# Attention output products in plain float32 instead of three split passes

## The diff under test

Four products change their form: Wo of self attention ("wo") and Wo of cross attention ("xo"), each for both rows. Their weights are no longer split, and neither are the attention outputs that they multiply. ScalarE copies the folded self-attention output as float32 into x32 (which later holds the transposed state of the same row), and the cross-attention output is read as VectorE wrote it (on). TensorE makes one plain float32 matmul of 512 columns for each slice, in place of three fp32r passes. Two waits are new, since buffers are shared for longer: the transposed state of row j is copied into x32 after the self output product of row j, and the second row's normalised cross output after the first row's output product. Eight half-tile instructions for the weights (four on ScalarE, four on VectorE) go away, and those on the attention outputs: two subtractions of 128x448, four copies and four subtractions of 128x224.

```diff
@@ -48,7 +48,8 @@
 
 SLOT = {"wk": 7, "wv": 1, "ctx0": 2, "xk": 3, "ctx1": 4, "wo": 6, "xv": 5, "xo": 0, "f0": 1, "f1": 3, "f2": 6, "f3": 2, "f4": 7, "f5": 4,
         "f6": 5, "f7": 0, "g0": 1, "g1": 3, "g2": 6, "g3": 2}
-SPLITS = list(SLOT)
+PLAIN = ("wo", "xo")
+SPLITS = [name for name in SLOT if name not in PLAIN]
 SLOTS = 8
 
 
@@ -98,9 +99,9 @@
         "k_ready ks_done q_ready qraw_done qf_ready qs_done v_ready v_done "
         "ck_ready ck_done cv_ready cv_done "
         "sc_ready mx_done sub_done exp_done sum_done rtotal_done norm_done pt_ready pt_done av_ready oraw_done "
-        "of_ready ot_hi_done ot_lo_done y1_ready x1_done "
+        "of_ready ot_done y1_ready x1_done "
         "cq_ready q2_done cs_ready clip_done cexp_done cav_ready "
-        "rz_done on_done bo_done cot_hi cot_lo y2_ready ystats_done yaggr_done ysc_step yg_done xb_done x2_done "
+        "rz_done on_done bo_done y2_ready ystats_done yaggr_done ysc_step yg_done xb_done x2_done "
         "mask_step rs_step gamma_done rows_ready rsilu_done rhf_done turned ht_done hd_ready odd_done near_step "
         "fly_step hid_hi_done hid_lo_done y3_ready out_ready out_done").split()
 
@@ -124,7 +125,7 @@
 
         s = {n: sem(n) for n in SEMS}
         x_in = [sem(f"x_in_{j}") for j in range(NB)]
-        arrived = {(n, h): sem(f"in_{n}_{h}") for n in SPLITS + ["xq"] for h in range(2)}
+        arrived = {(n, h): sem(f"in_{n}_{h}") for n in SPLITS + ["wo", "xo", "xq"] for h in range(2)}
         wq_in = [sem(f"in_wq_{c}") for c in range(KC)]
 
         slots = [[sb(f"slot{n}_{part}", [P, KC * D], F32R) for part in ("hi", "lo")] for n in range(SLOTS)]
@@ -406,9 +407,12 @@
                 pe.matmul(bank[6 + j][:, 0:QT], fold_v[:], oraw[:, j], start=True, stop=True).then_inc(s["of_ready"], 1)
 
             def self_output(j, out):
-                split_ready("wo")
-                pe.wait_ge(s["ot_lo_done"], j + 1)
-                rows("wo", j, out[0:T, :]).then_inc(s["y1_ready"], 1)
+                for half in range(2):
+                    pe.wait_ge(arrived["wo", half], 16 * KC)
+                pe.wait_ge(s["ot_done"], j + 1)
+                for c in range(KC):
+                    last = plain_rows("wo", x32[:, c, j * T:(j + 1) * T], c, out[0:T, :], c == 0, c == KC - 1)
+                last.then_inc(s["y1_ready"], 1)
 
             def cross_scores(n):
 
@@ -438,16 +442,21 @@
                                          e2[:, n % 2, h, mt * T:(mt + 1) * T], start=first and mt == 0, stop=done, skip_group_check=True)
                 last.then_inc(s["cav_ready"], 1)
 
+            def plain_rows(name, rows, c, out, start, stop):
+
+                w = raw[SLOT[name]][:].rearrange("p (c d) -> p c d", c=KC)
+                return pe.matmul(out, rows, w[:, c], start=start, stop=stop, skip_group_check=True)
+
             def cross_output(j):
 
-                w, out = weight("xo"), out_bank(j, 0)[0:T, :]
-                split_ready("xo")
+                out = out_bank(j, 0)[0:T, :]
+                for half in range(2):
+                    pe.wait_ge(arrived["xo", half], 16)
                 pe.wait_ge(s["bo_done"], j + 1)
                 pe.matmul(out[:, QT:D], ones[0:1, :], bo[0:1, QT:D], start=False, stop=False, skip_group_check=True)
                 for c in range(KC):
-                    pe.wait_ge(s["cot_lo"], 2 * j + c // 2 + 1)
-                    last = three_pass(pe, out, both(xt, slice(None), c, slice(j * T, (j + 1) * T)), both(w, slice(None), c),
-                                      False, c == KC - 1, skip_group_check=True)
+                    pe.wait_ge(s["on_done"], 2 * j + c // 2 + 1)
+                    last = plain_rows("xo", on[:, c // 2, c % 2], c, out, False, c == KC - 1)
                 last.then_inc(s["y2_ready"], 1)
 
             def up_rows(p, kcs):
@@ -619,7 +628,7 @@
             def split_hi(name, half):
 
                 src, hi, _ = halves(name, half)
-                act.wait_ge(arrived[name, half], 16 * KC if name in ROW_PARTS else 16)
+                act.wait_ge(arrived[name, half], 16)
                 act.activation(hi, src, ACT.Copy).then_inc(s["split_hi"], 1)
 
             def own_x_hi(j):
@@ -671,11 +680,12 @@
 
             def outputs_hi(j):
                 act.wait_ge(s["of_ready"], j + 1)
-                act.activation(xt[0][:, :, j * T:(j + 1) * T], bank[6 + j][:, 0:QT].rearrange("p (c t) -> p c t", c=KC),
-                               ACT.Copy).then_inc(s["ot_hi_done"], 1)
+                act.activation(x32[:, :, j * T:(j + 1) * T], bank[6 + j][:, 0:QT].rearrange("p (c t) -> p c t", c=KC),
+                               ACT.Copy).then_inc(s["ot_done"], 1)
 
             def rows_turned(j):
                 act.wait_ge(s["xt_ready"], NB + j + 1)
+                act.wait_ge(s["y1_ready"], j + 1)
                 act.activation(x32[:, :, j * T:(j + 1) * T], bank[6][:, 0:QT].rearrange("p (c t) -> p c t", c=KC),
                                ACT.Copy).then_inc(s["x32_done"], 1)
 
@@ -691,10 +701,6 @@
                 for h in range(HQ):
                     act.wait_ge(s["cs_ready"], HQ * n + h + 1)
                     act.activation(e2[:, n % 2, h], bank[h][0:KP, 0:QT], ACT.Exp, scale=SCALE).then_inc(s["cexp_done"], 1)
-
-            def cross_out_hi(j, p):
-                act.wait_ge(s["on_done"], 2 * j + p + 1)
-                act.activation(xt[0][:, 2 * p:2 * p + 2, j * T:(j + 1) * T], on[:, p], ACT.Copy).then_inc(s["cot_hi"], 1)
 
             def output_bias(j):
 
@@ -775,14 +781,9 @@
                     outputs_raw(0)
                 if u == 5:
                     outputs_hi(0)
-                if u == 6:
-                    split_hi("xo", 0)
-                    split_hi("xo", 1)
                 pt_copy(u)
                 if u == 0:
                     exp(3)
-                if u in (0, 1):
-                    split_hi("wo", u)
                 if u in (2, 4):
                     exp(u + 2)
                 if u in (3, 5):
@@ -808,9 +809,7 @@
             split_hi("f3", 0)
             cross_query(1, bank[6])
             split_hi("f3", 1)
-            cross_out_hi(0, 0)
             output_bias(0)
-            cross_out_hi(0, 1)
             cross_exp(3)
             cross_exp(4)
             cross_exp(5)
@@ -819,9 +818,7 @@
 
             act.activation(fence_act[:], ones[0:1, 0:1], ACT.Silu)
             split_hi("f4", 0)
-            cross_out_hi(1, 0)
             output_bias(1)
-            cross_out_hi(1, 1)
             split_hi("f4", 1)
             for p in range(len(ITEMS)):
                 if p == TS - 1:
@@ -902,11 +899,6 @@
                     dve.wait_ge(s["norm_done"], u - 1)
                 dve.reciprocal(rtotal[:, u % 2], total[:, u % 2]).then_inc(s["rtotal_done"], 1)
 
-            def outputs_lo(j):
-                dve.wait_ge(s["ot_hi_done"], j + 1)
-                dve.tensor_tensor(xt[1][:, :, j * T:(j + 1) * T], bank[6 + j][:, 0:QT].rearrange("p (c t) -> p c t", c=KC),
-                                  f32(xt[0][:, :, j * T:(j + 1) * T]), ALU.subtract).then_inc(s["ot_lo_done"], 1)
-
             def add_self(j, src):
                 dve.wait_ge(s["y1_ready"], j + 1)
                 dve.tensor_tensor(x[:, j], src[0:T, :], x[:, j], ALU.add).then_inc(s["x1_done"], 1)
@@ -925,12 +917,9 @@
                 total, values = (out_bank(j, i)[:, 2 * p * T:2 * (p + 1) * T].rearrange("p (h t) -> p h t", h=2) for i in range(2))
                 dve.reciprocal(rz[:, p], total).then_inc(s["rz_done"], 1)
                 dve.wait_ge(s["rz_done"], 2 * j + p + 1)
+                if j:
+                    dve.wait_ge(s["y2_ready"], j)
                 dve.tensor_tensor(on[:, p], values, rz[:, p], ALU.mult).then_inc(s["on_done"], 1)
-
-            def cross_out_lo(j, p):
-                dve.wait_ge(s["cot_hi"], 2 * j + p + 1)
-                part = slice(2 * p, 2 * p + 2), slice(j * T, (j + 1) * T)
-                dve.tensor_tensor(xt[1][:, part[0], part[1]], on[:, p], f32(xt[0][:, part[0], part[1]]), ALU.subtract).then_inc(s["cot_lo"], 1)
 
             def delta_statistics(j):
                 dve.wait_ge(s["y2_ready"], j + 1)
@@ -1036,8 +1025,6 @@
             invert_total(2)
             split_lo("ctx1", 1)
             invert_total(3)
-            split_lo("wo", 0)
-            split_lo("wo", 1)
             from_maximum(4)
             from_maximum(5)
             invert_total(4)
@@ -1046,7 +1033,6 @@
             from_maximum(6)
             from_maximum(7)
             invert_total(6)
-            outputs_lo(0)
             invert_total(7)
             split_lo("xv", 1)
 
@@ -1064,14 +1050,11 @@
             dve.wait_ge(s["wide_in"], 48)
             add_self(0, bank[4])
             statistics(1, 0)
-            split_lo("xo", 0)
             apply(1, 0)
             context_values(0, bank[5])
-            split_lo("xo", 1)
             context_values(1, bank[4])
             split_lo("f0", 0)
             context_values(2, bank[5])
```

(5 more changed lines are left out.)

## The program it belongs to

```python
# x: (16, 112, 512), context: (16, 375, 512), all float32, 16 heads of 32
def self_attention(x, Wq, Wk, Wv, Wo, Wdown, Wup):
    q_r, k_r, v_r = (heads(x @ W.T) @ Wdown for W in (Wq, Wk, Wv))
    attn = softmax(q_r @ k_r.T / sqrt(32))
    y = (attn @ v_r) @ Wup
    return merge(y) @ Wo.T                      # output product 1

def cross_attention(h, ctx, mask, Wq, bq, Wk, bk, Wv, bv, Wo, bo, gamma, beta, rs):
    q, k, v = h @ Wq.T + bq, ctx @ Wk.T + bk, ctx @ Wv.T + bv
    scores = clip(where(attend, clip(q @ k.T / sqrt(32), -50, 50), -10000), -50, 50)
    delta = merge(softmax(scores) @ v) @ Wo.T + bo   # output product 2
    delta = clip(rs, 0, 0.3) * delta
    return layernorm(delta) * gamma + beta

def ffn(h, W1, W2, W3):                         # hidden width 2048
    return walsh_hadamard(silu(h @ W1.T) * (h @ W3.T)) @ W2.T

x = x + self_attention(layernorm(x), ...)
x = x + cross_attention(layernorm(x), ctx, mask, ...)
x = x + ffn(layernorm(x), ...)
```

## The kernel as it stood

| | us |
|---|---|
| median of 3 runs | 198.34 |
| the profiled execution, whole | 198.25 |
| its span on the slowest core | 195.9 |
| TensorE busy (PE) | 188.5 (96%) |
| VectorE busy (DVE) | 139.5 (71%) |
| ScalarE busy (ACT) | 99.0 (51%) |
| GpSimd busy (POOL) | 23.3 (12%) |

### Its profile

The page is one execution under the profiler, slowest core; times in us unless marked ns, Lnnn a source line. Parts: engine busy times, 40 slices in busy tenths (PEclk is TensorE's granted clock), DMA queues, the critical chain, the costliest instruction groups (busy, mean ns, idle before and its releaser), DMA issues.

```text
span 195.9 us, 3599 instructions; the slowest of 8 cores (193.8 to 195.9 us)
## 1 busy us (share of the span) xinstructions
PE 188.5 (96%) x1434; PEld 150.5 (77%) x1434; DVE 139.5 (71%) x258; ACT 99.0 (51%) x183; POOL 23.3 (12%) x40
## 2 busy tenths in 40 slices
PE   8689999999999999999999999999999899999994
PEld 8589877988777788778777677777777677777773
DVE  1393358999975744979497798888787888798202
ACT  0465555876682742565464653457667474714000
POOL 1300000561156000610002100300000000000000
PEclk9979999999999999999999999999999999999999
DMA  4999889999405000870469000500799000000101
GB/s 133 228 253 311 232 188 222 308 299 255 142 12 207 3 0 0 201 231 3 134 207 294 14 0 3 214 2 0 236 289 324 13 0 0 0 3 0 47 0 47
DMA packets 9891, 24.76 MB, mean 126 GB/s; under 512 B 1943, under 2 KB 3447, under 8 KB 9876
## 3 DMA queue, kind: packets, MB, share of 16 engines
q1 hardware_dynamic: 9348, 24.45, 42.6%
q10 hardware_dynamic: 528, 0.10, 0.3%
HBM read 24.08 MB, written 0.46 MB: 125 GB/s over the span
## 4 chain that ended last, share of the span: by engine, by line
PE 86%; DVE 5%; ACTq 3%; ACT 3%; issue 1%; POOL 0%; DVEq 0%; POOLq 0%
PE bank L86 20%; PE bank L88 19%; PE bank L87 19%; PE bank L350 4%; PE bank L338 3%; PE bank L433 3%; PE bank L421 3%; PE bank L477 3%; PE bank L437 3%; PE bank L392 2%; DVE slot_lo L854 2%; ACTq L741 2%; PE bank L340 2%; PE bank L471 2%; DVE stage L926 2%; ACTq L742 2%
## 5 line engine op out<-in xcount | busy, mean ns | idle before, releaser
L854 DVE TENSOR_TENSOR slot_lo<-raw,slot_hi 128x1024 fp32r<-128x1024 f32 (+1 forms) x40 | 48.8, 1235 | 10.7 <-ACT slot_hi L623 10.6
L623 ACT ACTIVATE slot_hi<-raw 128x1024 fp32r<-128x1024 f32 (+1 forms) x40 | 40.6, 1030 | 3.9 <-DMA raw<-in_wk 2.2
L86 PE MATMUL bank<-slot_hi,xt_hi 128*112 128x512 f32 x88 | 38.4, 437 | 0.2 <-DVE slot_lo L854 0.2
L88 PE MATMUL bank<-slot_hi,xt_lo 128*112 128x512 f32 x88 | 34.6, 394 | 0.0
L87 PE MATMUL bank<-slot_lo,xt_hi 128*112 128x512 f32 x88 | 34.5, 393 | 0.0
L86 PE MATMUL bank<-slot_hi 128*128 128x376 f32 (+1 forms) x56 | 21.2, 379 | 0.1
L87 PE MATMUL bank<-slot_lo,slot_hi 128*128 128x376 f32 (+1 forms) x56 | 20.2, 361 | 0.0
L88 PE MATMUL bank<-slot_hi,slot_lo 128*128 128x376 f32 (+1 forms) x56 | 20.1, 360 | 0.0
L88 PEld LDWEIGHTS bank<-slot_hi,xt_lo 128*112 128x112 f32 x88 | 15.3, 174 | 5.0
L86 PEld LDWEIGHTS bank<-slot_hi,xt_hi 128*112 128x112 f32 x88 | 15.4, 174 | 3.9 <-DVE slot_lo L854 0.4
L87 PEld LDWEIGHTS bank<-slot_lo,xt_hi 128*112 128x112 f32 x88 | 15.4, 176 | 3.2
(11 more groups left out here) (117 smaller groups left out, 324.0 us busy)
## 6 DMA issues: line engine op xcount, KB each, us to landing
raw<-in_f SPq DMA_DIRECT2D x16, 512.0 KB, 6.2
raw<-in_g SPq DMA_DIRECT2D x8, 512.0 KB, 5.9
raw<-in_ctx SPq DMA_DIRECT2D x4, 375.0 KB, 9.2
raw<-in_wq SPq DMA_DIRECT2D x4, 256.0 KB, 7.1
raw<-in_wk SPq DMA_DIRECT2D x2, 512.0 KB, 9.5
raw<-in_wv SPq DMA_DIRECT2D x2, 512.0 KB, 10.9
raw<-in_xk SPq DMA_DIRECT2D x2, 512.0 KB, 7.8
raw<-in_wo SPq DMA_DIRECT2D x8, 128.0 KB, 7.0
```

Of the source, the lines that this page charges most:

```text
L86: pe.matmul(out, w[0], m[0], start=start, stop=False, **kind)
L88: return pe.matmul(out, w[1], m[0], start=False, stop=stop, **kind)
L623: act.activation(hi, src, ACT.Copy).then_inc(s["split_hi"], 1)
L854: dve.tensor_tensor(lo, src, f32(hi), ALU.subtract).then_inc(s["split_lo"], 1)
```

## Measured

The edit cost 2.0% of the run time.

The changed kernel took 202.27 us (median of 4 runs, 201.12 to 202.91) against 198.22 us for the kernel before on the same chip; the ratio is 1.0197 with a 95% interval of 1.016 to 1.0235. It is slower by 4.05 us. In a later call the same two kernels took 200.16 and 198.42 us, a ratio of 1.0109 (1.007 to 1.0149).

What follows compares the result with a forecast made beforehand. TensorE was taken as the limit from about 28 us, busy for 96% of the span. 198.34 us plus 2.2 for four longer output products less 0.1 for removed splits gave 200.4 us, range 199.5 to 201.1.

Steps and rivals of the forecast that it cites:

- the product term: Four attention output products on TensorE: plain float32 makes each 0.5 to 0.6 us longer, adding 2.0 to 2.4 us.
- The sum: Whole kernel: 198.34 us, plus 2.2 for the four output products, less 0.1 for removed splits, giving 200.4 us.
- Each product is then 0.5 to 0.6 us longer: Each output product on TensorE: 2.92 us in twelve fp32r passes, against 3.43 us plain plus nothing to 0.1 us.
- nothing to 0.1 us: Allowance in each plain output product for the change of shape, added to 3.43 us for its four slices.
- The splits that go away give little back: Removed ScalarE and VectorE splits of weights and attention outputs hardly shorten TensorE's waits; 0.1 us taken off.
- The deduction of 0.1 us: Taken off the forecast time for the ScalarE and VectorE splits that go away.
- TensorE's two waits behind 28 us: 0.2 us at line 446 (ScalarE's bias) and 0.7 us at line 471 (feed-forward, VectorE); neither expected to move much.
- The way to no slowdown: VectorE, freed of about 8 us, shrinks waits in feed-forward and around 106 to 111 us by 2 us: 198.4 us.

Runs made afterwards that it cites:

- the plain kernels: Kernels with plain float32 output products: changed kernel (202.27 us), same with six more small start products (199.94), all splits kept (199.87), self attention's product alone (200.19).
- the kernel before with the longer start: The kernel before with six more small products of ones before the first query product (9 in place of 3); 198.0 us, ratio 1.0021.

## Looking back

### Why the prediction was wrong

**The direction held, and so did the mechanism of the product term.** The forecast was a slowdown to 200.4 us (range 199.5 to 201.1), because TensorE is the limit behind 28 us and a plain float32 product takes it longer than twelve fp32r passes. The measured time was 202.27 us against 198.22, outside the range. The main cause of the lasting loss is the plain form itself: four output products went from 2.87 to 2.95 us each to 3.52 to 3.62 us. From the first to the last three-pass product every core takes 169.8 to 170.0 us in place of 167.2 to 167.3, so 2.65 us more. With the splits of weights and attention outputs all left in and only the products made plain, that stretch is 169.9 us as well.

The sum had 2.1 us, the measured loss is 4.05. Of the 2.0 us between them 1.4 are a term that the sum did not have, the clock of single cores, 0.45 are the size of the product term (2.65 for 2.2), and 0.1 is what was taken off for the splits that go away.

**The step that failed most: the sum had nothing for the clock of single cores.** The profile had shown two of eight cores at a mean clock of 0.99 and a dip in the third digit of the clock string, and the prediction said nothing of them. The metric is the slowest of eight cores, and the whole time lies about 2 us (1.8 to 2.4) above the span of that core in every execution, so one such core is enough. A core at 0.991 or less needs about 2 us more (median spans 198.9 against 196.9 us in the changed kernel, 195.9 against 194.1 us in the kernel before), and one at 0.983 needs 3.3 to 3.8 us more (200.2 to 200.7 us). In the four executions behind the 202.27 us, 15 of 32 core spans of the changed kernel were at 0.991 or less, and the slowest core was one of them each time: 199.0 us at 0.991 in the execution of 201.12 us, 200.2 to 200.7 us at 0.983 in the three of 202.06 to 202.91 us. That is how the 1.4 us which the products leave unexplained came in. In the kernel before, run beside later kernels, it was 29 of 184 spans, and in 2 of 23 executions one at 0.983.

When the changed kernel was run again, 2 of 48 spans had a low clock and the time was 200.16 us, inside the forecast range. That hit is partly luck: its distance to the kernel before, 1.7 us, is small because the kernel before had the low clocks that time (9 of 11 executions), while the cores at full clock stood 2.9 us apart. Whether the many low clocks behind the 202.27 us were the chip, the hour or chance stays open; the repeat shows only that they don't belong to the change as such. Where the cores at 0.983 lost their time is not known. Nine cores at 0.991 or less are in a trace: eight of them were at half clock for about 3.4 us between 10 and 16 us, and one lost its clock near 110 us, behind a stall.

**The step that was mis-sized: "Each product is then 0.5 to 0.6 us longer".** It measured 0.61 to 0.67 us (3.53 - 2.89 = 0.64, 3.53 - 2.92 = 0.61, 3.62 - 2.95 = 0.67, 3.52 - 2.87 = 0.65). The streaming time was forecast well: eight records of 512 columns come 0.43 us apart (8 x 0.43 = 3.44 us, forecast 3.43), twelve fp32r passes 0.232 us apart (2.79 us). But the old product had been read from its first matmul to the next group's (2.92 us), which holds about 0.1 us of handover to other kinds of matmuls, and the new one was put at its pure streaming time plus "nothing to 0.1 us". The plain product pays that handover too: in three of the four its second record starts 0.52 us behind the first, and in two the next group starts 0.52 us behind the last record, where the others are 0.43 apart. Like against like, 3.44 - 2.79 = 0.65 us. Four of these make 2.6 us in place of 2.2.

In "FP8 and Floating Point Precision", section "TensorE Precision Notes", the Trainium skill says "True FP32: 4 passes through PE array". The trace agrees in kind: a slice of two records takes 0.86 us, which is four times 0.215, against three times 0.232 for the three fp32r passes.

**"The splits that go away give little back": right, and it is nothing.** The deduction of 0.1 us was not earned. VectorE did 7.6 us less and ScalarE 5.1 us less, yet TensorE's two waits behind 28 us stayed at 0.7 and 0.2 us. The way to no slowdown (a lead of VectorE that shrinks these waits by 2 us) did not occur in any of the plain kernels: the wait on VectorE in the feed-forward part is 0.7 us in each. The prediction's reason, that VectorE is paced anew there by TensorE's rows, is what the chain shows: from TensorE's handover to its next matmul behind VectorE it is 5.78 us before and after the change, two splits of later weights (1.03 and 1.22 us) among the steps between, so a lead won earlier does not reach it.

**Idle time and half clock.** In the six cores of the profiles before and after whose clock fell between 10 and 16 us, TensorE had been idle for 1.4 to 2.1 us before the first query product, had gone on at full clock and then fell while it was busy. But cores with waits of 1.3 and 1.7 us (the changed kernel), 2.15 us (its repeat) and 1.8 us (twice, with more small products in front) kept full clock, so the length of the wait alone does not decide it. In "TensorE: Matmul & The Clock Gate", section "Part 1: The HAM clock gate", the Trainium skill describes a clock that halves to 1.2 GHz after idleness and comes back with activity. The trace agrees on the two levels (0.21 against 0.11 us between matmuls of 224 columns) and on the order, idle first and half clock after.

**The range.** It allowed 0.7 to 0.9 us for the size of the product term and none for the clocks, though the runs of before spread by 1.2 us on their own. The median of the kernel before moved from 197.6 to 198.4 us between calls, and that of the changed kernel from 200.2 to 202.3.

### What to carry to other kernels

When two forms of a product are compared by rows, both must be read the same way: pure spacing against pure spacing, or first start to the next group's start for both. A slice in plain float32 with 512 moving columns cost 0.86 us and three fp32r passes 0.70 us, so where TensorE is the limit the splits pay for themselves even if they keep two other engines busy. For a metric that takes the slowest of eight cores, look at every core's clock and start before fixing a range, and judge small changes by a stretch between two fixed instructions on all cores, which here agreed to 0.3 us or better over the eight cores of every profile but one with stalls in the middle, while the median time of one kernel moved by 2 us.

### What the runs showed of the hardware that was not expected

A half-clock stretch in the start (12.4 to 15.8 us on core 3 of the changed kernel) costs its core some 2 us of span, and it shows as a mean clock of 0.991, which looks harmless. The kernel issues small products of ones to keep TensorE busy there. With six more of them in the kernel before, 8 of 80 core spans still had a clock of 0.991 or less. Over all three kernels that got the six it was 9 of 144 spans, against 14 of 96 for the kernel before beside them. So they may make it rarer, which these few runs do not settle.

One such low clock comes from a stall in the middle of the kernel. In the profile of the kernel before with the longer start, TensorE of core 2 stood for 1.66 us inside one group of score products, with no wait that the profile can name, and then ran at a lower clock (0.82 in 110 to 115 us). Start, duration, operation:

```profile
105.32 1.41 PE L421 MATMUL bank<-stage 32*125 32x112 f32 x31
108.38 0.55 PE L421 MATMUL bank<-stage 32*125 32x112 f32 x1 [1.66 <-issue]
108.86 1.72 PE L433 MATMUL bank<-stage,ones 125*32 125x448 f32 x8
```

From its first to its last three-pass product this core took 169.7 us in place of 167.3. Core 1 had a pause of 1.48 us in the same group, kept its clock there, and lost only 0.6 us. From the start of that group to the transposes behind it core 1 took 4.8 us, where core 5 of the kernel before took 4.2 us without a pause: its groups there ran stretched (1.63 us for score sums that took 0.96 us on core 1). What makes this pause was not tried.
